# The low-rank way down from the float16 halves of x, in four column quarters, moved behind the fourth block

## The chip, the cores and the metric

One Trainium2 chip, all 8 cores, one element of the batch on each; nothing is exchanged between cores. The metric is the device time of the slowest core, in microseconds (us).

## The reference

For each batch element, with x of 512 x 2048, and r = 32 the rank of the adapter that the element's label picks:

```python
result = einsum('sd,od->so', x, weight)                  # 512 x 2048
low = einsum('sd,dr->sr', x, lora_A[label])              # way down: 512 x 32
result = result + einsum('sr,or->so', low, lora_B_w) * 0.5   # way up
# then a layer quantised to int8
w_int8, w_scale = quantise(ffn_weight)                   # by row: amax / 127, round, clip
x_int8, x_scale = quantise(result)                       # by row
out = x + (x_int8 @ w_int8.T) * x_scale * w_scale.T
```

The first layer has to be exact enough that rounding to int8 comes out as the reference's. So each float32 operand is split in two parts, high and low, and three of the four products are summed: high by high, high by low, low by high.

## The kernel before, in words

Everything is transposed, with the features in the partitions. The 2048 rows of `weight` are 16 blocks of 128; y, the result of the first layer, is made block by block, with 16 chunks of the contraction each, so 48 products of 128x128 by 128x512. The blocks' order of work is written out by hand in each engine's program.

- Blocks 0 to 2 (`EARLY` = 3) use parts in fp32r, `early_high` and `early_low` of x, `w_early` of w: x needs no scaling for that. Blocks 0 and 1 run as x arrives (`first_products`), block 2 behind them (`early_products`, line 822).
- Blocks 3 to 15 use float16 halves. x is multiplied by a power of two for each row (`x_factors` line 579, `x_scale` 591, eight pieces of two chunks, on VectorE), then split into `x_halves` (`x_high` 404 on ScalarE, `x_low` 595 on VectorE). Each w block gets one factor: ScalarE takes a sum of |w| (`w_sum` 423), GpSimd a maximum over partitions (`w_over_partitions` 356), VectorE makes the factor (`w_scales` 604), ScalarE the high half (`w_high` 428), VectorE the low one (`w_low` 614). Blocks 3 and 4 are interleaved by hand (`by_x_high` 856, `by_x_low` 870); from block 5 on `products` (876) does a block in one go. Blocks 13 to 15 are done by halves of the columns, the first halves of all three first; a block, or a half of one, is a unit.
- The way down (`lora_down` 896) multiplies a, spread over 128 columns (`a_stack`, made by ScalarE in line 467 and VectorE's `a_low` 619), by `early_high` and `early_low`: 32 products in fp32r, ahead of block 2. Then ScalarE copies the sum (478), TensorE spreads it (`spread_low` 904), ScalarE (484) and VectorE (`stack_low` 625) split it again, and for the float16 blocks VectorE scales it (`scale_low` 632). The way up (`lora_up` 889) is one product at the end of each unit; `early_up` (909) holds those of units 0 and 1, within block 2. `b_high` (417) and `b_low` (561) split its weights.
- When a unit is done, its sum leaves PSUM: units 0 to 2 by `take_early` (638) on VectorE; then `take_y` (432) on ScalarE writes |y| into one of two banks (`abs_ps`) and y to SBUF, and `y_largest` (643) on VectorE keeps the running maximum in `y_tops`. Four banks hold the sums; `low_ps`, `spread_ps` and the two of `abs_ps` are the other four. The two of `abs_ps` first hold the sums that give x's factors.
- Beside blocks 5 and up the second layer's weight is made int8: `w2_largest` 653 (VectorE), a maximum over partitions on GpSimd, `w2_scales` 659 (VectorE), `round_w2` 444 (ScalarE). VectorE's loop (line 750) does for each k: `w_low(k)`, `b_low(k)`, `y_largest`, `w2_largest`, `w_scales(k + 1)`, `w2_scales`.
- The loads are issued by SyncE (SP) in a fixed order: w(3), w(4), w2(0), w2(1), w(5), w(6), w(7), then w2 and w in turn. `load_w` (287) waits until the place of w(k) is free, `load_w2` (293) for w2(0) until `low_done` (its place holds `a_stack`) and until block 2's w and b have been split. A wait of SP holds all loads behind it.
- At the end `out_unit` (926) makes the 16 tiles of the output, and `finish` (696) scales them.

Of the kernel before, what the change touches and what calls it, by code (L numbers as in the profile page):

```python
# [48 lines left out]
def build_program(nc, T, D, R, L):  # L49
# [28 lines left out]
    BANKS = 4  # L78
    RESULTS = 8
# [19 lines left out]
    with ExitStack() as ctx:  # L99
# [27 lines left out]
        a_stack = at("a_stack", [P, C, QUADS, R], F32R, at_w2_raw)  # L127
# [15 lines left out]
        sum_parts = at("sum_parts", [P, T], BF16, at_w2_scale + 3 * K)  # L143
        unscale = at("unscale", [P, T], F32, at_w2_scale + 4 * K)
# [53 lines left out]
        early_used = sem("early_used")  # L198
        a_high_ready = sem("a_high_ready")
# [57 lines left out]

        def unit_bank(u):
            return banks[u % BANKS][:, 0:units[u][2]]

# [16 lines left out]
        def _(sp):  # L277
# [61 lines left out]
        def _(pool):  # L339
# [31 lines left out]

            for k in range(EARLY, LAG + 1):
                w_over_partitions(k)
# [19 lines left out]
        def _(act):  # L393
# [23 lines left out]
            def b_high(k):  # L417
                if k >= B_SLOTS:
                    act.wait_ge(y_done, k - B_SLOTS + 1)
                scale = {} if k < EARLY else {"scale": w_factor[:, k:k + 1]}  # L420
                copy(b_stack[:, k % B_SLOTS, :], b_rows(k), ACT.Copy, **scale).then_inc(b_high_ready, 1)
# [10 lines left out]
            def take_y(u):  # L432
                k, first, n = units[u]
                if u >= 2:
                    act.wait_ge(y_tops_ready, u - 1)
                if u < EARLY:
                    act.wait_ge(y_early_taken, u + 1)
                    copy(abs_ps[u % 2][:, 0:n], y[:, k, first:first + n], ACT.Abs).then_inc(y_abs_ready, 1)
                else:
                    act.wait_ge(y_done, u + 1)  # L440
                    copy(abs_ps[u % 2][:, 0:n], unit_bank(u), ACT.Abs, scale=w_unscale[:, k:k + 1]).then_inc(y_abs_ready, 1)  # L441
# [25 lines left out]
            copy(a_stack[:, :, 0::2, :], a_raw[:, :].rearrange("p (c r) -> p c r", c=C).unsqueeze(2  # L467
                 ).to_broadcast([P, C, 2, R]), ACT.Copy).then_inc(a_high_ready, 1)
# [19 lines left out]
            w_high(3)  # L488
            b_high(3)
# [50 lines left out]
        def _(dve):  # L540
# [20 lines left out]
            def b_low(k):  # L561
                under, s = slice(P // 2, P), k % B_SLOTS
                b_under = b_stack[under, s, :]
# [54 lines left out]

            def a_low():
                dve.wait_ge(a_high_ready, 1)  # L620
                v.tensor_tensor(a_stack[:, :, 1::2, :], a_raw[:, :].rearrange("p (c r) -> p c r", c=C).unsqueeze(2
                                ).to_broadcast([P, C, 2, R]), a_stack[:, :, 0::2, :].bitcast(F32), ALU.subtract
                                ).then_inc(a_split, 1)
# [19 lines left out]
            def y_largest(u):  # L643
# [3 lines left out]
                if u == 0:  # L647
                    v.tensor_copy(y_tops[:, cols], abs_ps[0][:, 0:n]).then_inc(y_tops_ready, 1)
                else:
                    dve.wait_ge(y_tops_ready, u)  # L650
                    v.tensor_tensor(y_tops[:, cols], abs_ps[u % 2][:, 0:n], y_tops[:, cols], ALU.max).then_inc(y_tops_ready, 1)  # L651
# [44 lines left out]
            def finish(n):  # L696
# [5 lines left out]
                v.scalar_tensor_tensor(out=result[:, n % RESULTS, :], in0=banks[(UNITS + n) % BANKS][:, :],  # L702
# [18 lines left out]
            a_low()  # L721
# [28 lines left out]
            for k in range(LAG, NB - 1):  # L750
# [47 lines left out]
        def _(pe):  # L798
# [57 lines left out]
            def by_x_high(k, h):  # L856

                if h == 0:
                    if k >= BANKS:
                        wait_y_taken(pe, k - BANKS)  # L860
# [3 lines left out]
                for c in range(C):  # L864
                    if c % CP == 0:
                        pe.wait_ge(x_high_ready, c // CP + 1)
                    mm(banks[k % BANKS][:, :], w_halves[k - EARLY][:, h, c, :], x_halves[:, 0, c, :],  # L867
                       start=h == 0 and c == 0, stop=False)

            def by_x_low(k):  # L870
                for c in range(C):
# [125 lines left out]
```

## Time and profile before

| | us |
|---|---|
| median of 3 runs | 269.6 (269.38 to 270.18) |
| the profiled execution, device time | 270.88 |
| its span on the slowest core (6) | 268.8 |
| spans of the eight cores | 264.4 to 268.8 |
| PE (TensorE, matmuls) busy | 254.4 (95%) |
| DVE (VectorE) busy | 213.2 (79%) |
| ACT (ScalarE) busy | 145.7 (54%) |
| POOL (GpSimd) busy | 36.0 (13%) |
| chain that ended last | DVE 37%, PE 27%, DMA 12%, issue 11%, ACT 5% |

The profiled execution is one run with the profiler on; the span is from its first to its last instruction, and the device time has some 2 us around it. Busy time of PE holds its pipelined ends: successive matmuls of 512 columns start 0.216 us apart and are shown as 0.38 long. A clock of 1.00 is 2.4 GHz on TensorE, 0.5 is 1.2 GHz.

### The profile page before, as it was taken

How to read it: one execution, taken by the hardware profiler on the slowest of the kernel's cores; microseconds unless marked ns; L12 is line 12 of the kernel's file. 1: busy time of each engine (PE TensorE's matmuls, PEld its weight loads, DVE VectorE, ACT ScalarE, POOL GpSimd, SP SyncE). 2: the span in 40 equal slices, each digit the busy share in tenths (PEclk: the TensorE clock that was granted, in tenths of full speed). 3: DMA queues.
4: the chain of work that ended last, by engine and by line, in shares of the span. 5: the costliest groups of instructions: out<-in, count | busy, mean ns of one | idle time of the engine just before them, and what ended most of it. 6: DMA issues, size and time to landing. Idle time of an engine off the chain costs nothing.

```text
span 268.8 us, 3274 instructions; the slowest of 8 cores (264.4 to 268.8 us)
## 1 busy us (share of the span) xinstructions
PE 254.4 (95%) x1286; PEld 142.3 (53%) x1286; DVE 213.2 (79%) x244; ACT 145.7 (54%) x154; POOL 36.0 (13%) x47
## 2 busy tenths in 40 slices
PE   8999899999999499999999999996999999999994
PEld 3467568764444134444444444784898444444441
DVE  1555578599875999999999999999679899889443
ACT  2696854794507857767866957855317262222000
POOL 0030000000000322211212312211010106420000
PEclk9999999999999979999999999997999999999999
DMA  6999445059054186586586577514214639997322
GB/s 67 306 331 281 177 132 199 2 140 317 23 171 163 20 302 185 170 291 191 182 273 208 182 254 208 197 77 158 88 71 156 154 161 229 233 281 233 119 78 78
DMA packets 11326, 47.65 MB, mean 177 GB/s; under 512 B 1392, under 2 KB 1520, under 8 KB 7472
## 3 DMA queue, kind: packets, MB, share of 16 engines
q1 hardware_dynamic: 9792, 43.00, 50.2%
q0 software_dynamic: 1232, 2.36, 5.1%
q10 hardware_dynamic: 288, 2.10, 2.4%
q8 instruction: 10, 0.16, 0.2%
q14 instruction: 4, 0.03, 0.1%
HBM read 43.25 MB, written 4.19 MB: 176 GB/s over the span
## 4 chain that ended last, share of the span: by engine, by line
DVE 37%; PE 27%; DMA 12%; issue 11%; ACT 5%; SPq 4%; POOL 3%; DVEq 0%; ACTq 0%
PE bank L937 20%; DVE w_halves L616 10%; DVE w_part L656 9%; DMA x_raw<-xt 7%; DMA w_raw<-w 6%; DVE w_inverse L664 4%; DVE y_tops L651 3%; POOL w_scale L363 3%; PE low_ps L900 3%; DVE w_bytes L668 3%; SPq L285 2%; DVE x_raw L592 2%; SPq L280 2%; DVE b_stack L568 1%; PE bank L883 1%
## 5 line engine op out<-in xcount | busy, mean ns | idle before, releaser
L883 PE MATMUL bank<-x_halves,w_halves 128*128 128x512 f16 (+1 forms) x224 | 76.3, 340 | 7.0 <-DVE w_halves L616 7.0
L885 PE MATMUL bank<-x_halves,w_halves 128*128 128x512 f16 (+1 forms) x224 | 76.3, 341 | 0.0
L884 PE MATMUL bank<-x_halves,w_halves 128*128 128x512 f16 (+1 forms) x224 | 76.1, 340 | 0.0
L937 PE MATMUL bank<-w_ints,y_ints 128*128 128x512 bf16 x256 | 55.8, 379 | 0.0
L447 ACT ACTIVATE w_ints<-w_bytes 128x2048 bf16<-128x2048 int8 x16 | 30.4, 1900 | 25.0 <-DVE w_bytes L668 25.0
L937 PEld LDWEIGHTS bank<-w_ints,y_ints 128*128 128x128 bf16 x256 | 24.9, 98 | 29.6
L430 ACT ACTIVATE w_halves<-w_raw,w_factor 128x2048 f16<-128x2048 f32 x13 | 26.0, 2001 | 23.8 <-DVE w_factor L612 23.8
L668 DVE TENSOR_TENSOR w_bytes<-w_raw,w_inverse 128x2048 int8<-128x2048 f32 x16 | 36.7, 2292 | 0.6
L656 DVE TENSOR_REDUCE w_part<-w_raw 128x128 f32<-128x2048 f32 x16 | 36.4, 2277 | 0.1
L883 PEld LDWEIGHTS bank<-x_halves,w_halves 128*128 128x128 f16 x224 | 22.3, 99 | 25.6 <-issue 10.4
L885 PEld LDWEIGHTS bank<-x_halves,w_halves 128*128 128x128 f16 x224 | 22.2, 99 | 16.9 <-issue 0.7
L884 PEld LDWEIGHTS bank<-x_halves,w_halves 128*128 128x128 f16 x224 | 22.4, 100 | 16.0 <-issue 0.8
L616 DVE SCALAR_TENSOR_TENSOR w_halves<-w_raw,w_factor,w_halves 128x2048 f16<-128x2048 f32 x13 | 30.5, 2345 | 0.0
L425 ACT ACTIVATE w_ints<-w_raw 128x2048 bf16<-128x2048 f32 x11 | 21.0, 1909 | 16.1 <-DMA w_raw<-w 16.1
L358 POOL PARTITION_ALL_REDUCE w_all<-w_top x13 | 14.4, 1106 | 106.8 <-ACT w_ints L425 62.8
L363 POOL PARTITION_ALL_REDUCE w_scale<-w_part x16 | 11.4, 710 | 67.1 <-DVE w_part L656 67.1
L702 DVE SCALAR_TENSOR_TENSOR result<-bank,y_scale,w_scale 128x512 f32<-128x512 f32 x16 | 11.8, 748 | 10.6 <-PE bank L937 10.6
L664 DVE RECIPROCAL w_inverse<-w_scale 128x128 f32<-128x128 f32 x16 | 15.3, 953 | 0.6
L547 DVE TENSOR_TENSOR early_low<-x_raw,early_high 128x1024 fp32r<-128x1024 f32 (+1 forms) x10 | 10.1, 1012 | 6.4 <-ACT early_high L399 6.4
L867 PE MATMUL bank<-x_halves,w_halves 128*128 128x512 f16 x64 | 14.2, 379 | 0.0
L441 ACT ACTIVATE abs_ps<-bank,w_unscale 128x512 f32<-128x512 f32 (+1 forms) x16 | 9.0, 565 | 9.3 <-PE bank L893 8.4
L552 DVE TENSOR_TENSOR w_early<-w_raw,w_early 128x512 fp32r<-128x512 f32 x8 | 5.5, 691 | 9.8 <-ACT w_early L410 9.8
(94 smaller groups left out, 291.1 us busy)
## 6 DMA issues: line engine op xcount, KB each, us to landing
w_raw<-w SPq DMA_DIRECT2D x14, 1024.0 KB, 5.0
w_raw<-w SPq DMA_DIRECT2D x13, 1088.0 KB, 6.3
out<-result SPq DMA_DIRECT2D x16, 256.0 KB, 3.3
x_raw<-xt SPq DMA_DIRECT2D x6, 512.0 KB, 10.9
x_again<-x SPq DMA_DIRECT2D x4, 512.0 KB, 7.6
w_raw<-w ACTq DMA_DIRECT2D x2, 1024.0 KB, 7.8
result<-x POOLq DMA_DIRECT2D x8, 256.0 KB, 8.1
w_raw<-w SPq DMA_DIRECT2D x6, 256.0 KB, 8.6
```

Of the source, the lines that this page charges most:

```text
L363: nc.gpsimd.partition_all_reduce(w2_scale[:, j * P:(j + 1) * P], w2_part[:, j % 2, :], P, bass.bass_isa.ReduceOp.max).then_inc(w2_top_read ...
L425: copy(scratch(k), w_block(k).rearrange("p (c n) -> p c n", c=C), ACT.Abs, accum_out=w_top[:, k:k + 1]).then_inc(w_top_ready, 1)
L430: copy(half(k, 0), w_block(k), ACT.Copy, scale=w_factor[:, k:k + 1]).then_inc(w_high_ready, 1)
L447: copy(w2_ints[:, q, :, m * P:(m + 1) * P].rearrange("p (c l) n -> p c l n", l=2), w2_bytes[:, :, :, :].rearrange("p c n l -> p c l n"), A ...
L616: v.scalar_tensor_tensor(out=half(k, 1), in0=w_block(k), scalar=w_factor[:, k:k + 1], in1=half(k, 0), op0=ALU.mult, op1=ALU.subtract).then ...
L656: v.tensor_reduce(w2_part[:, j % 2, :], w2_raw[:, at, :, :, :].rearrange("p c n l -> p n c l"), AX_XY, ALU.max, apply_absolute_value=True) ...
L664: step(v.reciprocal(w2_inverse[:, j % 2, :], scale))
L668: v.tensor_tensor(w2_bytes[:, :, :, :], w2_raw[:, j % RAW_SLOTS, :, :, :], w2_inverse[:, j % 2, :].unsqueeze(1).unsqueeze(3).to_broadcast( ...
L883: mm(bank, wh[:, c, :], x_halves[:, 0, c, cols], start=c == 0, stop=False)
L884: mm(bank, wh[:, c, :], x_halves[:, 1, c, cols], start=False, stop=False)
L885: mm(bank, wl[:, c, :], x_halves[:, 0, c, cols], start=False, stop=False)
L937: last = mm(bank[:, :], y_ints[:, c, t * P:(t + 1) * P], w2_ints[:, q, c, :], start=c == 0, stop=c == C - 1)
```

## The change

- `lora_down` now multiplies float16 halves of a (`a_over`, `a_under`, 32 columns a chunk) by the float16 halves of x. The four products of a chunk (high and low of a by high and low of x) go each to its own 32 partitions of `low_ps`: 64 products. It runs behind block 3, between the parts of block 4.
- a gets a factor of its own for that: ScalarE sums |a|, GpSimd takes the maximum, VectorE's `a_scales` makes the factor; ScalarE and VectorE then split a. The inverse comes back in `low_factor`, when `low_ps` is copied.
- The way up of units 0 to 4 follows behind the way down. Units 0 to 2 use `low_early`, made by `unscale_low`; the others `low_stack` as it is. `early_up` now has three units.
- Units 0 to 4 all hold their banks until then, so a fifth is needed: `sums_ps` (one of `abs_ps`). Up to unit 5, |y| has the other bank alone.
- w2(0) no longer waits, w2(1) waits for block 2's w alone. `w_sum(6)` on ScalarE goes behind the first three |y|. VectorE's order between blocks 3 and 6 is new.

```diff
@@ bank_of, abs_of
+        def bank_of(u):
+            return sums_ps if u == FIFTH else banks[(u if u < FIFTH else u - 1) % BANKS]
+        def last_in_bank(u):
+            return u - BANKS - 1 if u <= FIFTH + BANKS else u - BANKS
+        def abs_of(u):
+            return abs_ps[1 if u <= FIFTH else u % 2][:, 0:units[u][2]]
@@ SyncE, load_w2
-                if j == 0:
-                    sp.wait_ge(low_done, 1)
+                if j == 1:
                     sp.wait_ge(w_low_ready, w_count(EARLY - 1))
-                    sp.wait_ge(b_ready, EARLY)
@@ GpSimd
+            pool.wait_ge(a_top_ready, 1)
+            nc.gpsimd.partition_all_reduce(a_all[:, :], a_top[:, :], P, bass.bass_isa.ReduceOp.max).then_inc(a_all_ready, 1)
@@ ScalarE, take_y
-                if u >= 2:
-                    act.wait_ge(y_tops_ready, u - 1)
+                if u > 0:
+                    act.wait_ge(y_tops_ready, u if u <= FIFTH + 1 else u - 1)
@@ ScalarE, order
-            copy(a_stack[:, :, 0::2, :], a_raw[:, :].rearrange("p (c r) -> p c r", c=C).unsqueeze(2
-                 ).to_broadcast([P, C, 2, R]), ACT.Copy).then_inc(a_high_ready, 1)
+            copy(a_over[:, :, :], a_raw[:, :].rearrange("p (c r) -> p c r", c=C), ACT.Abs, accum_out=a_top[:, :]
+                 ).then_inc(a_top_ready, 1)
...
             b_high(2)
+            act.wait_ge(a_factor_ready, 1)
+            copy(a_over[:, :, :], a_raw[:, :].rearrange("p (c r) -> p c r", c=C), ACT.Copy, scale=a_factor[:, :]
+                 ).then_inc(a_high_ready, 1)
             x_high(0)
-            act.wait_ge(low_done, 1)
-            copy(low_parts[:, :], low_ps[:, :], ACT.Copy, scale=LORA_SCALING / 2).then_inc(low_copied, 1)
+            act.wait_ge(early_used, TOGETHER)
+            w_sum(3)
             x_high(1)
             x_high(2)
-            act.wait_ge(early_used, TOGETHER)
-            w_sum(3)
-            act.wait_ge(low_spread, 1)
-            copy(low_stack[:, :], spread_ps[:, :], ACT.Copy).then_inc(low_high_ready, 1)
+            w_high(3)
+            b_high(3)
             x_high(3)
             x_high(4)
             x_high(5)
-            w_high(3)
-            b_high(3)
...
             w_high(5)
+            act.wait_ge(low_done, 1)
+            copy(low_parts[:, :], low_ps[:, :], ACT.Copy, scale=low_factor[:, :]).then_inc(low_copied, 1)
+            act.wait_ge(low_spread, 1)
+            copy(low_stack[:, :], spread_ps[:, :], ACT.Copy).then_inc(low_high_ready, 1)
             b_high(5)
-            w_sum(6)
             taken = 0
             while taken < done_with[LAG - SLOTS]:
                 take_y(taken)
                 taken += 1
+            w_sum(6)
@@ VectorE, new functions
+            def a_scales():
+                dve.wait_ge(a_all_ready, 1)
+                step(v.tensor_scalar(a_power[:, :].bitcast(I32), a_all[:, :].bitcast(I32), EXPONENT_BITS, None,
+                                     ALU.bitwise_and))
+                step.settle()
+                step(v.tensor_scalar(a_unscale[:, :], a_power[:, :], W_FLOOR, 1.0 / TOP, ALU.max, ALU.mult))
+                step.settle()
+                step(v.reciprocal(a_factor[:, :], a_unscale[:, :]))
+                v.tensor_scalar(low_factor[:, :], a_unscale[:, :], LORA_SCALING, None, ALU.mult).then_inc(a_factor_ready, 1)
+            def unscale_low():
+                dve.wait_ge(low_stack_ready, 1)
+                v.tensor_tensor(low_early[:, :], low_stack[:, :].bitcast(F32), unscale[:, :], ALU.mult
+                                ).then_inc(low_stack_ready, 1)
@@ VectorE, order
-            a_low()
+            a_scales()
             x_factors()
             x_scale(0)
             x_scale(1)
             x_scale(2)
             early_w_low(2)
-            x_scale(3)
-            stack_low()
-            x_scale(4)
-            x_scale(5)
             w_scales(3)
             b_low(2)
-            x_scale(6)
-            x_scale(7)
+            for n in range(3, PIECES):
+                x_scale(n)
             w_low(3)
             b_low(3)
             x_low(0)
-            take_early(0)
+            x_low(1)
             w_scales(4)
-            scale_low()
-            for n in range(1, PIECES):
+            a_low()
+            for n in range(2, PIECES):
                 x_low(n)
-            w_scales(5)
             w_low(4)
             b_low(4)
             x_unscales()
+            w_scales(5)
+            w_low(5)
+            stack_low()
+            unscale_low()
+            b_low(5)
+            take_early(0)
             take_early(1)
             take_early(2)
             seen = 0
-            for k in range(LAG, NB - 1):
+            while seen < EARLY:
+                y_largest(seen)
+                seen += 1
+            w2_largest(0)
+            w_scales(6)
+            w2_scales(0)
+            for k in range(LAG + 1, NB - 1):
@@ TensorE
             def lora_down():
                 pe.wait_ge(a_split, 1)
                 for c in range(C):
-                    for part in (early_high, early_low):
-                        last = mm(low_ps[:, :], a_stack[:, c, :, :].rearrange("p a r -> p (a r)"), part[:, c, :],
-                                  start=c == 0 and part is early_high, stop=c == C - 1 and part is early_low)
+                    for n, (part, h) in enumerate(((a_over, 0), (a_under, 0), (a_over, 1), (a_under, 1))):
+                        last = mm(low_ps[n * QUAD:(n + 1) * QUAD, :], part[:, c, :], x_halves[:, h, c, :],
+                                  start=c == 0, stop=c == C - 1)
...
-            lora_down()
-            early_products(2, {1: turn_unscales, 4: spread_low, 13: early_up})
-            lora_up(2)
+            early_products(2, {5: turn_unscales})
             by_x_high(3, 0)
             by_x_high(3, 1)
+            by_x_low(3, range(0, 4))
             by_x_high(4, 0)
-            by_x_low(3)
+            by_x_low(3, range(4, C))
+            lora_down()
+            by_x_low(4, range(0, C), {10: spread_low})
+            by_x_high(4, 1, {12: early_up})
             lora_up(3)
-            by_x_low(4)
-            by_x_high(4, 1)
             lora_up(4)
```

## Rows read from the trace of the kernel before

**Rows 1.** Waits of core 6: who waited for whom; us in total, times, longest.
```profile
PE bank L883 <- DVE w_halves L616: 7.0, 2, 4.4
```

**Rows 2.** Timeline of PE; start us, us, engine, line, operation.
```profile
89.77 0.59 PE L893 MATMUL bank<-low_stack,b_stack 128*128 128x512 f32 x1
94.74 0.38 PE L883 MATMUL bank<-x_halves,w_halves 128*128 128x512 f16 x1 [4.38 <-DVE w_halves L616]
```

**Rows 3.** Chain that ended last; start us, us, what.
```profile
92.25 2.35 DVE w_halves L616
...
102.19 2.34 DVE w_halves L616
...
181.72 2.36 DVE w_halves L616
184.07 0.14 issue
184.21 0.27 PE bank L883
```

**Rows 4.** Timeline of DVE, 36 to 84 us.
```profile
36.31 1.23 DVE L621 TENSOR_TENSOR a_stack<-a_raw,a_stack 128x1024 fp32r<-128x1024 f32 x1
37.45 0.69 DVE L582 TENSOR_SCALAR unscale<-abs_ps 128x512 int32<-128x512 int32 x1
...
39.09 3.50 DVE L592 TENSOR_TENSOR x_raw<-x_raw,factor 128x1024 f32<-128x1024 f32 x3
42.51 2.28 DVE L558 TENSOR_TENSOR w_early<-w_third,w_early 128x2048 fp32r<-128x2048 f32 x1
44.71 1.22 DVE L592 TENSOR_TENSOR x_raw<-x_raw,factor 128x1024 f32<-128x1024 f32 x1
50.08 1.39 DVE L629 TENSOR_TENSOR low_stack<-spread_ps,low_stack 32x512 fp32r<-32x512 f32 x2 [4.15 <-ACT low_stack L484]
...
62.68 8.03 DVE L597 TENSOR_TENSOR x_halves<-x_raw,x_halves 128x1024 f16<-128x1024 f32 x7
71.51 0.15 DVE L607 TENSOR_SCALAR w_power<-w_all 128x1 int32<-128x1 int32 x1 [0.79 <-POOL w_all L358]
...
74.91 1.29 DVE L641 TENSOR_TENSOR y<-bank,factor 128x512 f32<-128x512 f32 x2
...
83.46 0.69 DVE L648 COPY y_tops<-abs_ps 128x512 f32<-128x512 f32 x1 [4.62 <-ACT abs_ps L438]
```

**Rows 5.** Timeline of ACT: |w| of blocks 3 and 6.
```profile
47.57 1.90 ACT L425 ACTIVATE w_halves<-w_raw 128x2048 f16<-128x2048 f32 x1
49.37 0.19 ACT L425 ACTIVATION_READ_ACCUMULATOR w_halves<-w_raw 128x1 f32 x1
...
80.94 1.91 ACT L425 ACTIVATE w_ints<-w_raw 128x2048 bf16<-128x2048 f32 x1 [6.56 <-DMA w_raw<-w]
```

**Rows 6.** Timeline of PE: way down, its follower, and a third of block 4.
```profile
37.59 0.50 PE L900 MATMUL low_ps<-early_high,a_stack 128*128 128x512 f32 x1 [0.48 <-DVE a_stack L621]
...
44.98 0.39 PE L826 MATMUL bank<-early_high,w_early 128*128 128x512 f32 x1
...
72.44 3.63 PE L874 MATMUL bank<-x_halves,w_halves 128*128 128x512 f16 x16
75.90 3.62 PE L867 MATMUL bank<-x_halves,w_halves 128*128 128x512 f16 x16
```

**Rows 7.** Timeline of PE: products of 32 columns, and what follows them.
```profile
19.90 0.40 PE L841 MATMUL abs_ps<-x_abs,ones 128*32 128x512 bf16 x4
20.23 1.21 PE L810 MATMUL bank<-early_high,w_early 128*128 128x512 f32 x4
...
33.29 0.61 PE L841 MATMUL abs_ps<-x_abs,ones 128*32 128x512 bf16 x8
33.84 1.19 PE L810 MATMUL bank<-early_high,w_early 128*128 128x512 f32 x4
```

**Rows 8.** Timeline of POOL: the first and the longest reduction of a column.
```profile
49.70 0.38 POOL L358 PARTITION_ALL_REDUCE w_all<-w_top  x1 [33.09 <-ACT w_halves L425]
...
92.69 2.12 POOL L358 PARTITION_ALL_REDUCE w_all<-w_top  x1 [3.94 <-ACT w_ints L425]
```

**Rows 9.** DMA issues: w(3); w(3) and w(4); w(5); w(6): KB each, median us to landing.
```profile
w_raw<-w SPq DMA_DIRECT2D x1, 1088.0 KB, 7.5
w_raw<-w SPq DMA_DIRECT2D x2, 1088.0 KB, 8.8
w_raw<-w SPq DMA_DIRECT2D x1, 1088.0 KB, 9.2
w_raw<-w SPq DMA_DIRECT2D x1, 1088.0 KB, 6.2
```

**Rows 10.** Stretches of core 6: busy time (x instructions), granted clock, DMA share, GB/s.
```profile
core 6: us, PE busy (x) PEld busy (x) DVE busy (x) ACT busy (x) POOL busy (x), PEclk, DMA share, GB/s
92.00:94.00 2.00, 0.00 (x0) 0.00 (x0) 2.00 (x2) 2.00 (x3) 1.31 (x1) 1.00 0.46 66
95.00:99.00 4.00, 4.00 (x13) 1.52 (x12) 3.50 (x7) 1.17 (x2) 0.71 (x1) 0.59 0.96 302
```

More of the change, by code:

```diff
@@ L148, in build_program @@
         b_third = at("b_third", [P, P], F32, small[0])
+        b_zeroth = at("b_zeroth", [P, P], F32R, small[0] + 512)
+        a_over = at("a_over", [P, C, R], F16, small[0] + K)
         y_tops = little("y_tops", [P, T], F32)
@@ L151, in build_program @@
         ident = little("ident", [P, P], F32)
+        a_top = little("a_top", [P, 1], F32)
+        a_all, a_power, a_unscale, a_factor, low_factor = (
+            at(name, [P, 1], F32, at_w2_scale + 352 + 32 * n)
+            for n, name in enumerate(("a_all", "a_power", "a_unscale", "a_factor", "low_factor")))
         w_top = little("w_top", [P, NB], F32)
@@ L198, in build_program @@
         early_used = sem("early_used")
+        a_top_ready = sem("a_top_ready")
+        a_all_ready = sem("a_all_ready")
+        a_factor_ready = sem("a_factor_ready")
         a_high_ready = sem("a_high_ready")
@@ L256, in half, with b_place @@
             return w_halves[(k - EARLY) % SLOTS][:, h, :, :].rearrange("p c n -> p (c n)")
+        def bank_of(u):
+            return sums_ps if u == FIFTH else banks[(u if u < FIFTH else u - 1) % BANKS]
         def unit_bank(u):
-            return banks[u % BANKS][:, 0:units[u][2]]
+            return bank_of(u)[:, 0:units[u][2]]
+        def last_in_bank(u):
+            return u - BANKS - 1 if u <= FIFTH + BANKS else u - BANKS
+        def abs_of(u):
+            return abs_ps[1 if u <= FIFTH else u % 2][:, 0:units[u][2]]
+        def b_place(k):
+            return b_zeroth[:, :] if k == 0 else b_stack[:, k % B_SLOTS, :]
         def scratch(k):
@@ L417, in b_high @@
             def b_high(k):
-                if k >= B_SLOTS:
+                if k > B_SLOTS:
                     act.wait_ge(y_done, k - B_SLOTS + 1)
                 scale = {} if k < EARLY else {"scale": w_factor[:, k:k + 1]}
-                copy(b_stack[:, k % B_SLOTS, :], b_rows(k), ACT.Copy, **scale).then_inc(b_high_ready, 1)
+                copy(b_place(k), b_rows(k), ACT.Copy, **scale).then_inc(b_high_ready, 1)
             def w_sum(k):
@@ L433, in take_y @@
                 k, first, n = units[u]
-                if u >= 2:
-                    act.wait_ge(y_tops_ready, u - 1)
+                if u > 0:
+                    act.wait_ge(y_tops_ready, u if u <= FIFTH + 1 else u - 1)
                 if u < EARLY:
                     act.wait_ge(y_early_taken, u + 1)
-                    copy(abs_ps[u % 2][:, 0:n], y[:, k, first:first + n], ACT.Abs).then_inc(y_abs_ready, 1)
+                    copy(abs_of(u), y[:, k, first:first + n], ACT.Abs).then_inc(y_abs_ready, 1)
                 else:
                     act.wait_ge(y_done, u + 1)
-                    copy(abs_ps[u % 2][:, 0:n], unit_bank(u), ACT.Abs, scale=w_unscale[:, k:k + 1]).then_inc(y_abs_ready, 1)
+                    copy(abs_of(u), unit_bank(u), ACT.Abs, scale=w_unscale[:, k:k + 1]).then_inc(y_abs_ready, 1)
                     copy(y[:, k, first:first + n], unit_bank(u), ACT.Copy, scale=w_unscale[:, k:k + 1]).then_inc(y_taken, 1)
@@ L561, in b_low @@
             def b_low(k):
-                under, s = slice(P // 2, P), k % B_SLOTS
-                b_under = b_stack[under, s, :]
+                under = slice(P // 2, P)
+                b_under = b_place(k)[under, :]
                 dve.wait_ge(b_high_ready, k + 1)
@@ L701, in finish @@
                     dve.wait_ge(result_stored[n % RESULTS], DMA * (n // RESULTS))
-                v.scalar_tensor_tensor(out=result[:, n % RESULTS, :], in0=banks[(UNITS + n) % BANKS][:, :],
+                v.scalar_tensor_tensor(out=result[:, n % RESULTS, :], in0=bank_of(UNITS + n)[:, :],
                                        scalar=y_scale[:, t:t + 1], in1=w2_scale[:, cols], op0=ALU.mult, op1=ALU.mult
@@ L854, in turn_unscales, with by_x_high @@
                 last.then_inc(unscale_turned, 1)
-            def by_x_high(k, h):
+            def by_x_high(k, h, between=None):
                 if h == 0:
-                    if k >= BANKS:
-                        wait_y_taken(pe, k - BANKS)
                     pe.wait_ge(w_high_ready, w_count(k))
@@ L866, in by_x_high, with by_x_low @@
                         pe.wait_ge(x_high_ready, c // CP + 1)
[L867 to L871, printed above, removed]
+                    mm(unit_bank(k), w_halves[k - EARLY][:, h, c, :], x_halves[:, 0, c, :], start=h == 0 and c == 0, stop=False)
+                    if between and c in between:
+                        between[c]()
+            def by_x_low(k, chunks, between=None):
+                for c in chunks:
                     if c % CP == 0:
                         pe.wait_ge(x_low_ready, c // CP + 1)
-                    mm(banks[k % BANKS][:, :], w_halves[k - EARLY][:, 0, c, :], x_halves[:, 1, c, :], start=False, stop=False)
+                    mm(unit_bank(k), w_halves[k - EARLY][:, 0, c, :], x_halves[:, 1, c, :], start=False, stop=False)
+                    if between and c in between:
+                        between[c]()
             def products(u, between=None):
@@ L891, in lora_up @@
                 pe.wait_ge(b_ready, k + 1)
-                pe.wait_ge(low_stack_ready, 1 if k < EARLY else 2)
-                mm(unit_bank(u), b_stack[:, k % B_SLOTS, :], low_stack[:, first:first + n], start=False, stop=True
+                pe.wait_ge(low_stack_ready, 2 if k < EARLY else 1)
+                low = low_early if k < EARLY else low_stack
+                mm(unit_bank(u), b_place(k), low[:, first:first + n], start=False, stop=True
                    ).then_inc(y_done, 1)
@@ L927, in out_unit @@
                 q, t = out_units[n]
-                bank = banks[(UNITS + n) % BANKS]
+                bank = bank_of(UNITS + n)
                 if n < BANKS:
```

20 lines of the change are left out of this document (10 added, 10 removed).

## The prediction

> **What bounds the kernel now.** I read the waits first. Over the whole span TensorE (PE) waits 7.0 us for VectorE's (DVE) second halves of the w blocks, in two pieces, the longer 4.4 us [rows 1]. Its timeline places that one: block 5's way up is issued at 89.77, block 6 begins at 94.74 [rows 2]. The other lies before block 15, at 181.7 to 184.2. The chain of waits says what lies between: from 92.25 to 181.72 the end hangs on DVE alone, one `w_low` every 9.94 us (102.19 - 92.25), and TensorE takes over at 184.21 [rows 3]. TensorE needs 48 x 0.216 + 0.23 = 10.6 us for a block, so it falls behind DVE in blocks 6 to 12, and catches up in blocks 13 and 14, which it does by halves (half the columns, half the time). So two statements carry everything: (a) the start of block 15 is DVE's, and comes 89.5 us after DVE's `w_low(6)`; (b) TensorE time saved before block 6 helps only where it makes DVE reach `w_low(6)` earlier. My milestone M is the end of `w_low(6)`, now 92.25 + 2.35 = 94.60.
>
> Before M, DVE works without a gap worth the name from 36.3, but for three waits: 4.15 us at 45.9 for the low rank's way down, 0.8 us at 70.7, and 4.62 us at 78.9 for the first |y| [rows 4]. The last is a DMA in disguise: ScalarE (ACT) has `w_sum(6)` ahead of that |y|, and waits 6.56 us for w(6) [rows 5], whose load is issued only behind `b_low(4)`, at 74.75.
>
> **The change, step by step**, on core 6, in us of its trace.
>
> *Way down.* It removes 32 fp32r products: 44.98 - 37.59 = 7.4 us of TensorE [rows 6], and DVE's 4.15 us wait. It adds 64 products of 32 columns, four to a chunk. Eight of that form took 33.84 - 33.29 = 0.55 us until the next product, and four alone 20.23 - 19.90 = 0.33 [rows 7]: a further four cost 0.22, so sixteen fours are 16 x 0.22 + 0.1 = 3.6 us. The other bound is no overlap: 64 x 0.216 = 13.8. The rows are of this very form, so I take 3.6. On M the 13.8 is priced in a rival.
>
> The Trainium skill ("TensorE: Matmul & The Clock Gate", table in "Why this matters for your kernels") gives three 32-column products at once a speed-up of 2.38, not 3; with four at the same efficiency, my estimate from that page would be 64 x 0.216 / 3.2 = 4.3 us, 0.7 later than by the rows. These rows show the full four.
>
> *a's factor.* ACT's copy of `a` (1.04 us) becomes |a| with a sum (a quarter of w_sum's elements: under 0.8 us), then a POOL reduction and four one-column steps. |a| ends at about 33.9, POOL takes 0.38 [rows 8] (2.12 at most), DVE comes there at 36.3: hidden, with 0.3 us to spare even at 2.12. DVE's `a_low` (1.23) there is replaced by about 0.65 of small steps: `x_factors` starts at 36.95, not 37.45, and ACT's second small copy (0.6) fits before x_scale(0).
>
> *DVE, to x_low.* 36.95 + 1.64 + 3.42 (three x_scale) + 2.20 (`early_w_low(2)`) = 44.2 [rows 4]. Then, new, `w_scales(3)`. It needs w(3), issued at 35.22, landed 7.5 later [rows 9] = 42.7; ACT |w| 1.80 + 0.19 [rows 5], POOL 0.5: 45.3. **DVE waits 1.1 us.** This wait is new: `w_sum(3)` began at 47.57 and w(3) had 4.9 us of slack. And behind it in the DMA queues now stands w2(0), which the change issues at 36 instead of 54.7. Bounds for w(3)'s landing: 6.2 (a load alone), 7.5 (now, a pair), 9.2 (behind a pair [rows 9]). The pair's mean is 8.8, so its second took 10.1 against 7.5: mostly in order, so I add only 0.3.
> Then `w_scales(3)` 0.5, `b_low(2)` 0.3, five x_scale 5.7, `w_low(3)` and `b_low(3)` 2.75, two x_low 2.3, `w_scales(4)` 0.5, `a_low` 0.6, six x_low 6.9 (1.147 each): 45.3 + 19.5 = 64.9. `w_low(4)`, `b_low(4)`, x_unscales, `w_scales(5)`: 68.4. b_low(4) falls at 67.7, not 74.7: load_w(6) goes 7 us earlier and lands at 74, off the path. w(5) goes at 54.6 with w2(0), w2(1) out of its way, and takes 6.2, not 9.2.
>
> *TensorE.* Block 2 goes from 37.1 to 48.8 (its 48 products 10.9, unscales 0.8). Block 3 is then paced by ACT's x_high, the last at 53.7, and by `w_low(3)` at 54.2; block 4's first part by `w_high(4)` at 59.4 (w_factor 57.4 + 1.99); the rest of `by_x_low(3)` by x_low(7), to 65.4. All that TensorE saved is lost here; DVE decides. Then the serial part, all TensorE: way down 3.6 (69.0), 11 products 2.4, `spread_low` 0.9, 5 products 1.1, 13 products 2.8 [3.46 for 16, rows 6], first way up 0.2: **y_done(1) at 76.4**. The small chain beside it (low_parts behind `w_high(5)` at 70.4, spread, stack_low 1.42, unscale_low 0.6) is ready at about 75.0, hidden with 1.2 to spare; without that cover it costs its excess one for one.
>
> *To M.* DVE: three take_early 1.9: 78.3. From y_largest(0) to M it now takes 94.60 - 83.46 = 11.1. Units 0 to 5 share one |y| bank now, so y_largest(1) and (2) each wait for ACT's |y| (0.60 + 0.1) where two banks hid it: +1.3. `w_sum(6)` behind those |y| ends at 83, w2_largest(0) as late: hidden. M = 78.3 + 11.1 + 1.3 = 90.7, 3.9 earlier. Off go 0.3 for w2(0) and 0.4 for some eight handoffs of 0.05 that I did not count: **3.2 us**. TensorE ends block 5 at 88.3, so it still waits for M, 2.4 us instead of 4.4.
>
> *After M.* DVE's period holds, so block 15 starts 3.2 earlier. The half-clock stretch after the stall before block 6 (0.59 in 95 to 99 [rows 10]), if it goes, is absorbed before block 15. The tail moves as one.
>
> Cost at nothing: POOL's extra reduction; `w_sum(6)` behind the |y|; the fifth bank.
>
> **Sum.** The profiled execution took 270.88 (span 268.8); less 3.2, 267.7. The median of the runs is 269.6, 1.3 lower, and the sum comes off it likewise: **266.4**. Other cores, with DVE's `a_low` at 34.1 to 36.0 and no late w(3), gain 2 to 4; core 6 stays among the last.
>
> **Rivals.**
> A. *w2(0) shares with w(3)* (slower). If the three loads get equal shares, w(3) lands with the last: the second of the pair at 10.1, plus 1.09 MB at 302 GB/s [rows 10] 3.6, at most 13.7, so 48.9, and DVE waits 7.3, not 1.4. The sum becomes 3.2 - 5.9 = -2.7: 272.3. It decides from a landing 3.2 later than my 43.0 (46.2). For it: w(5) took 9.2 behind two others. Against: 7.5 and 10.1 are an order. Chance 0.10, with 0.03 of that only partway.
> B. *The clock falls in the paced stretch.* TensorE would be under half busy from 49.9 to 54.2. In 92 to 94 it was idle and in 95 to 99 was granted 0.59; that is 1.2 GHz in most of it. A like stretch costs 1.7 (0.41 x 4 us) on the serial part: 268.1. Against: it is never idle for 2 us there, and where it was idle for 4 us the fall was as long. Chance 0.15.
> C. *The quarters don't overlap* (the change doesn't do what it says): 10.2 on M, 3.2 - 10.2: 276.6. Rows 7 speak against. The Trainium skill ("TensorEngine Tiling (Array Packing)", "Key Properties") says that a change of tiling mode drains TensorE; the 0.11 more of a first four is all that rows 7 can hold of it. Chance 0.05.
> D. *w(3) is early* (6.2 as alone, or the slowest core is one where it lands in time): no wait, 3.2 + 1.4: 265.0. Chance 0.12.
> Forecast: 0.58.
>
> **Numbers.** About 0.3% (0.8 us) is what a measurement of this kernel can tell from no change. Forecast and D are faster, so is B but for a fifth of it: 0.82. Same (268.8 to 270.4): 0.03 of B, A partway: 0.07. Slower: the rest of A, C, and some of what I haven't seen: 0.11. Range: D's 265.0 less 0.5 for handoffs below; upward through B and part of A, to 268.9.
>
> **What would show it.** Right: no products of line 900's old form; 64 of 32 columns in 3.5 to 4.5 us near 65; DVE idle 1 to 2 us before `w_scales(3)`; TensorE's wait before block 6 at 2 to 3 us and M near 91; `w_low` still every 9.94 us; the wait before block 15 longer than 2.5 us. Wrong: quarters that start one after another; w(3) landing past 46; DVE's wait on |y| or on POOL in place of the one removed; or a tail that does not move with M.

## The result and the profile after

The changed kernel takes 269.2 us (median of 20 runs; the kernel before 270.4 in 20 runs beside it): ratio 0.9958, interval 0.9941 to 0.9975, so 1.1 us faster. On a second chip the ratio was 0.9948 (0.9933 to 0.9962). Forecast were 3.2 us. The direction held, the size was a third of it.

In some runs a part of the cores has a granted clock of 0.93 or less on average and takes some 5% longer or more: those runs, and in the profiles those cores, are left out of all that follows.

On the slowest core (now core 1), who waited for whom, for PE and for the way up's weights (us in total, times, longest):

```profile
PE bank L929 <- DVE w_halves L644: 7.0, 2, 4.3
...
ACT b_stack L446 <- PE bank L940: 3.8, 1, 3.8
...
DVE b_stack L596 <- ACT b_stack L446: 2.0, 1, 2.0
```

The first answers to [rows 1]: the same 7.0 us, but the two pieces have changed places, 2.7 before block 6 and 4.3 before block 15 (on five of the eight cores the sum is only 5.3 to 5.7). The others are new; no term of the sum had them. The timeline of PE shows the new way down as forecast, four products at once, sixteen times, and the wait before block 6 [rows 2]:

```profile
65.32 0.39 PE L948 MATMUL low_ps<-x_halves,a_over 128*32 128x512 f16 x1
65.33 0.39 PE L948 MATMUL low_ps<-x_halves,a_under 128*32 128x512 f16 x1
65.33 0.39 PE L948 MATMUL low_ps<-x_halves,a_over 128*32 128x512 f16 x1
65.33 0.39 PE L948 MATMUL low_ps<-x_halves,a_under 128*32 128x512 f16 x1
65.55 0.38 PE L948 MATMUL low_ps<-x_halves,a_over 128*32 128x512 f16 x1
...
68.89 2.55 PE L918 MATMUL abs_ps<-x_halves,w_halves 128*128 128x512 f16 x11
...
91.70 0.38 PE L929 MATMUL bank<-x_halves,w_halves 128*128 128x512 f16 x1 [2.69 <-DVE w_halves L644]
```

68.89 - 65.32 = 3.57 us for 64 products. DVE's timeline, against [rows 4]:

```profile
36.71 0.68 DVE L610 TENSOR_SCALAR unscale<-abs_ps 128x512 int32<-128x512 int32 x1
...
44.94 0.15 DVE L635 TENSOR_SCALAR w_power<-w_all 128x1 int32<-128x1 int32 x1 [0.90 <-POOL w_all L381]
...
64.47 2.34 DVE L644 SCALAR_TENSOR_TENSOR w_halves<-w_raw,w_factor,w_halves 128x2048 f16<-128x2048 f32 x1
...
74.39 0.69 DVE L673 TENSOR_TENSOR low_early<-low_stack,unscale 128x512 fp32r<-128x512 f32 x1
77.12 0.35 DVE L596 SCALAR_TENSOR_TENSOR b_stack<-w_raw,w_factor,b_stack 64x128 fp32r<-64x128 f32 x1 [2.03 <-ACT b_stack L446]
77.50 1.88 DVE L679 TENSOR_TENSOR y<-bank,factor 128x512 f32<-128x512 f32 x3
79.31 0.68 DVE L686 COPY y_tops<-abs_ps 128x512 f32<-128x512 f32 x1
80.65 0.69 DVE L689 TENSOR_TENSOR y_tops<-abs_ps,y_tops 128x512 f32<-128x512 f32 x1 [0.67 <-ACT abs_ps L463]
82.01 0.69 DVE L689 TENSOR_TENSOR y_tops<-abs_ps,y_tops 128x512 f32<-128x512 f32 x1 [0.67 <-ACT abs_ps L463]
...
89.21 2.34 DVE L644 SCALAR_TENSOR_TENSOR w_halves<-w_raw,w_factor,w_halves 128x2048 f16<-128x2048 f32 x1
...
99.15 2.35 DVE L644 SCALAR_TENSOR_TENSOR w_halves<-w_raw,w_factor,w_halves 128x2048 f16<-128x2048 f32 x1
```

The step from `w_low(6)` to `w_low(7)` is still 9.94 us (99.15 - 89.21). The chain that ended last shows where the 2.03 us before `b_low(5)` come from (start us, us, what):

```profile
76.18 0.48 PE bank L940 x2
...
76.68 0.41 ACT b_stack L446
...
77.12 0.03 DVE b_stack L596
...
77.50 1.88 DVE y L679 x3
```

`b_high(5)` puts its weights where those of block 1 lie (four places, of which block 0's has moved out), so it waits for the *second* way up (`if k > B_SLOTS: act.wait_ge(y_done, ...)`). Before the change that way up had been done at 53; now it comes at 76.6. And DVE has `b_low(5)` ahead of `take_early(0)`.

**The measure for all that follows.** Cores start apart: `x_factors` begins at 35.2 to 37.5 us before and at 33.8 to 36.7 in the changed kernel. So each core is measured from the start of its own `x_factors` to the start of its own `w_low(6)`, read from DVE's timeline of each core; I call it the way to block 6. From there to the start of `w_low(15)` it is 89.5 us on every core read here. What is left, from there to the end of the span, I call the tail.

| way to block 6, us | core 0 | 1 | 2 | 3 | 4 | 5 | 6 | 7 | mean |
|---|---|---|---|---|---|---|---|---|---|
| before | 52.9 | 54.2 | 54.8 | 53.3 | 53.4 | 53.1 | 54.8 | 53.2 | 53.7 |
| changed | 51.8 | 52.5 | 51.9 | 52.7 | 51.9 | 52.6 | 51.9 | 52.3 | 52.2 |

The tail is not one length. TensorE waits again before block 15, and where its granted clock falls behind that wait, the tail is 86.7 to 88.4 us; where it doesn't, 85.4 to 85.9 (all profiles, experiments too). Behind 4.3 us of waiting on core 1 of the changed kernel it is 87.8, on core 6 before the change 87.1:

```profile
181.16 0.37 PE L929 MATMUL bank<-x_halves,w_halves 128*128 128x256 f16 x1 [4.32 <-DVE w_halves L644]
```

```profile
core 1: us, PE busy (x) PEld busy (x) DVE busy (x) ACT busy (x) POOL busy (x), PEclk, DMA share, GB/s
181.00:185.00 4.00, 3.84 (x19) 2.77 (x20) 3.58 (x5) 1.26 (x4) 0.59 (x1) 0.50 0.47 199
...
core 6: us, PE busy (x) PEld busy (x) DVE busy (x) ACT busy (x) POOL busy (x), PEclk, DMA share, GB/s
184.00:188.00 4.00, 3.79 (x20) 2.79 (x21) 3.63 (x5) 1.31 (x4) 0.55 (x1) 0.57 0.49 205
```

The mean tail of the eight cores is 86.9 before and 87.1 in the changed kernel.

The forecast had for core 6 its 54.80 before, and (91.4 - 2.35) - 36.95 = 52.1 after. Theory 1: this way sets the end; the forecast took its "before" from a core where w(6) had come late, and left out the wait of `b_high(5)`. Rivals: the tail swallows part of it; w2(0) robs w(3); the new way down would gain but for its side costs.

### The profile page after: what moved, and what is told of

Same layout as the page of the kernel before. It is cut to its first block, busy times and chain, and to the rows that moved or that the text cites. A ratio compares the mean times of both kernels' runs of the same rounds, so it can differ in the third digit from the quotient of the medians.

```text
span 266.5 us, 3345 instructions; the slowest of 8 cores (262.8 to 266.5 us)
## 1 busy us (share of the span) xinstructions
PE 249.2 (94%) x1318; PEld 137.4 (52%) x1318; DVE 213.0 (80%) x248; ACT 146.2 (55%) x156; POOL 32.7 (12%) x48
## 4 chain that ended last, share of the span: by engine, by line
DVE 38%; PE 37%; issue 9%; DMA 7%; POOL 3%; ACT 3%; SPq 2%; DVEq 0%; ACTq 0%
PE bank L986 20%; DVE w_halves L644 10%; DVE w_part L694 9%; DMA x_raw<-xt 4%; DVE w_inverse L702 4%; DVE y_tops L689 3%; POOL w_scale L386 3%; DVE w_bytes L706 3%; DMA w_raw<-w 3%; PE abs_ps L910 2%; DVE x_raw L620 2%; PE bank L855 2%; PE bank L858 2%; PE bank L863 2%; PE bank L929 1%
## 5 line engine op out<-in xcount | busy, mean ns | idle before, releaser
L706 DVE TENSOR_TENSOR w_bytes<-w_raw,w_inverse 128x2048 int8<-128x2048 f32 x16 | 36.7, 2292 | 0.6
L381 POOL PARTITION_ALL_REDUCE w_all<-w_top x13 | 10.9, 842 | 95.9 <-ACT w_ints L450 74.0
L466 ACT ACTIVATE abs_ps<-bank,w_unscale 128x512 f32<-128x512 f32 (+1 forms) x15 | 8.4, 562 | 9.8 <-PE bank L940 9.1
L689 DVE TENSOR_TENSOR y_tops<-abs_ps,y_tops 128x512 f32<-128x512 f32 (+1 forms) x18 | 10.8, 600 | 2.3 <-ACT abs_ps L463 1.3
L424 ACT ACTIVATE early_high<-x_raw 128x1024 fp32r<-128x1024 f32 (+1 forms) x10 | 8.8, 885 | 7.0 <-DMA x_raw<-xt 7.0
```

The costliest lines, as they stand in the source:

```text
L706: v.tensor_tensor(w2_bytes[:, :, :, :], w2_raw[:, j % RAW_SLOTS, :, :, :], w2_inverse[:, j % 2, :].unsqueeze(1).unsqueeze(3).to_broadcast( ...
```

## The experiments

Ratios are to the kernel before, run beside each on the same chip.

**e1: one part of the change alone, on the kernel before.**

```diff
             b_high(5)
-            w_sum(6)
             taken = 0
             while taken < done_with[LAG - SLOTS]:
                 take_y(taken)
                 taken += 1
+            w_sum(6)
```

> The kernel before with one part of the change alone: the first three |y| on ScalarE ahead of w_sum(6). Theory 1 (what counts is the time from VectorE's x_factors to w_low(6), 53.2 to 54.8 us by core before, 51.8 to 52.7 after): y_largest(0) follows b_low(5) at once, the time falls to about 50.1 us on every core, and the kernel is 2.8 to 3.5 us faster than before, ratio 0.987 to 0.990, so faster than the changed kernel too. Rival (the tail behind block 15 takes gains back, so that VectorE's start of w_low(6) hardly counts): ratio 0.995 or more. Rival (w(6) is so late that w_scales(6) waits in its turn): the time falls by under 2 us on the cores where w(6) lands last.

Ratio **0.9859** (0.9826 to 0.9891), two to three times the gain of the whole change. (One run of 270.65 us is not in it, though no core's clock was low there; with it the means are 267.6 against 270.3, a ratio of 0.990.) The way to block 6 is 49.7 to 50.6 us, mean 49.9. DVE's timeline of its slowest core:

```profile
78.40 0.35 DVE L568 SCALAR_TENSOR_TENSOR b_stack<-w_raw,w_factor,b_stack 64x128 fp32r<-64x128 f32 x1
78.79 0.69 DVE L648 COPY y_tops<-abs_ps 128x512 f32<-128x512 f32 x1
79.58 1.49 DVE L651 TENSOR_TENSOR y_tops<-abs_ps,y_tops 128x512 f32<-128x512 f32 x2
```

The 4.62 us ahead of `y_largest(0)` [rows 4] are gone, with the old way down in place. The way fell by 3.8 on the mean of the cores, and the mean span of the cores over all runs by 3.5 (266.3 to 262.9): the end moves with `w_low(6)`, and of its rival only 0.3 us is left (the mean tail is 87.3). Two cores have 50.3 and 50.6: DVE waits 0.91 and 0.85 us there for the factor of w(5), where the others wait 0.24, and on one of them 0.47 for that of w(6). By the ratio the gain is 3.8 us, by the means of the runs 2.8 to 3.6; 2.8 to 3.5 were expected.

**e2: b_low(5) out of the way** of `take_early(0)`.

```diff
             unscale_low()
-            b_low(5)
             take_early(0)
...
             while seen < EARLY:
                 y_largest(seen)
                 seen += 1
+                if seen == 1:
+                    b_low(5)
```

> The changed kernel with b_low(5) on VectorE moved behind y_largest(0), so that take_early(0) no longer waits for ScalarE's b_high(5), which waits for the second way up. Theory 1: take_early(0) starts at y_done(1), some 1.0 us earlier against its x_factors; the time from x_factors to w_low(6) falls from 52.2 to 51.2; ratio to before 0.992 where the changed kernel has 0.996. Rival (that wait is hidden by something else in the |y| chain): the time stays at 52, ratio 0.996.

Ratio 0.9926 (0.9901 to 0.9950); 50.8 us on the cores without a late w(3), 51.85 in the changed kernel. DVE's timeline now has the first `take_early` wait for the way up itself:

```profile
74.38 0.69 DVE L673 TENSOR_TENSOR low_early<-low_stack,unscale 128x512 fp32r<-128x512 f32 x1
76.44 1.89 DVE L679 TENSOR_TENSOR y<-bank,factor 128x512 f32<-128x512 f32 x3 [1.37 <-PE bank L941]
```

So the missed wait costs 1.05 us.

**e3: two banks for |y|.**

```diff
         def abs_of(u):
-            return abs_ps[1 if u <= FIFTH else u % 2][:, 0:units[u][2]]
+            return (spread_ps if u <= FIFTH and u % 2 else abs_ps[1 if u <= FIFTH else u % 2])[:, 0:units[u][2]]
...
-                if u > 0:
-                    act.wait_ge(y_tops_ready, u if u <= FIFTH + 1 else u - 1)
+                if u >= 2:
+                    act.wait_ge(y_tops_ready, u if u == FIFTH + 1 else u - 1)
```

> The changed kernel with |y| of units 1 and 3 in spread_ps, so that two banks alternate as before the change. Theory 1 (one shared bank costs VectorE a wait of 0.67 us ahead of y_largest(1) and of y_largest(2)): from x_factors to w_low(6) 50.6 instead of 51.85 on cores without a wait for w(3); ratio 0.990 where the changed kernel has 0.995. Rival (w_sum(6) or w2(0)'s scales then come last instead): over 51.3, ratio 0.994.

50.73 us on the cores without a late w(3): the shared bank costs 1.12. A single run counts, 268.2 us, too few for a ratio. The chain of small steps on DVE has closed up:

```profile
77.40 0.68 DVE L686 COPY y_tops<-abs_ps 128x512 f32<-128x512 f32 x1
78.18 0.69 DVE L689 TENSOR_TENSOR y_tops<-spread_ps,y_tops 128x512 f32<-128x512 f32 x1
78.98 0.69 DVE L689 TENSOR_TENSOR y_tops<-abs_ps,y_tops 128x512 f32<-128x512 f32 x1
```

**e4: w2(0) held back** until `b_low(2)`.

```diff
-                if j == 1:
+                if j == 0:
+                    sp.wait_ge(b_ready, EARLY)
+                elif j == 1:
                     sp.wait_ge(w_low_ready, w_count(EARLY - 1))
```

> The changed kernel with w2(0)'s load held back until b_low(2), about 46 us, as its place in time was late before. Rival A of the prediction (w2(0) takes w(3)'s bandwidth): w(3) lands 1 us or more earlier on the cores that wait, VectorE's wait ahead of w_scales(3) goes from up to 0.9 us to 0, and the time falls by 0.2% or more. Theory 1: w(3) lands within 0.3 us of where it does, the wait stays within 0.3 us, and the ratio to before stays at 0.996.

Ratio 0.9919 (0.9891 to 0.9947). The wait ahead of `w_scales(3)` is 0.24 us on seven of eight cores and 1.01 on one; in the changed kernel, in two profiles, it was over 0.6 on eight of sixteen and at most 1.65. Here of a core without a late w(3):

```profile
42.27 0.15 DVE L637 TENSOR_SCALAR w_power<-w_all 128x1 int32<-128x1 int32 x1 [0.25 <-POOL w_all L383]
```

So rival A was true in kind, at about 0.4 us on the mean of the cores and 0.9 on the slowest of a run (266.7 to 265.8), not at its 5.9. The two ratios' intervals just overlap; I take the direction as likely, the size as rough. Holding w2(0) back does not rid every core of the wait: in this profile and the two of e7 it is over 0.5 us on 5 of 24 cores, up to 1.38, and on 26 of 56 in the seven profiles of the changed kernel and its variants that do not hold it back.

**The changed kernel again**, on the chip of e1, e2 and e4.

> The changed kernel itself, on the same chip as the others. All theories: ratio 0.994 to 0.998 to the kernel before, time from x_factors to w_low(6) 51.8 to 52.7 us on the eight cores.

0.9948; 51.85 to 53.3 us, the last with the wait of 1.65 for w(3), above the 52.7 expected.

**e5: the way down issued twice.**

```diff
                 pe.wait_ge(a_split, 1)
-                for c in range(C):
+                for c in list(range(C)) * 2:
```

> The changed kernel with the 64 products of the way down issued twice; low_ps is started afresh the second time, so the result is the same. Theory 1 (behind x_low(7) TensorE's products lie on the path that sets y_done(1), and so w_low(6), and the end): the 64 take 3.5 us again, w_low(6) comes 3.5 us later against x_factors (55.4 where 51.85 on cores without a wait for w(3)), and the span grows by the same 3.5: ratio to before 1.008. Rival (something else, ScalarE's chain or the loads, sets w_low(6), and TensorE has slack there): under 1.5 us, ratio 0.996 to 1.001.

The way to block 6 is 55.3 us on the cores without a late w(3), 3.45 more. No run counts here, so the ratio of 1.0064 says nothing; on the four cores of the profile that can be read the span from x_factors on is 232.1 us (means 267.95 - 35.9), 228.8 in the changed kernel's (264.4 - 35.6): 3.3 more. TensorE's serial part behind x_low(7) is on the path, microsecond for microsecond.

**e8: w_sum(6) ahead again**, in the changed kernel.

```diff
+            w_sum(6)
             while taken < done_with[LAG - SLOTS]:
                 take_y(taken)
                 taken += 1
-            w_sum(6)
```

> The changed kernel with its ScalarE order partly undone: w_sum(6) again ahead of the first three |y|. Theory 1 (in the changed kernel w(6) is issued at b_low(4), some 10 us before it is wanted, so the order is no longer worth much; the early load is): y_largest(0) comes 0.3 to 1.0 us later, the time from x_factors to w_low(6) 52.1 to 52.9 on cores without a wait for w(3), ratio 0.997 to 1.000. Rival (the order alone makes the changed kernel's gain, as it does in the kernel before): 3 us lost or more, ratio 1.005 or more.

No core of this profile can be read, and one run counts (269.2 us). So once more:

> The kernel of e8 (the changed kernel with w_sum(6) ahead of the first three |y|) once more, for a ratio. Theory 1 (the early load of w(6) has made the order worthless there): the time from x_factors to w_low(6) 52.1 to 52.9 on cores without a wait for w(3), ratio 0.995 to 1.000. Rival (the order makes the gain): 1.005 or more.

52.06 us on four cores, 0.2 more than the changed kernel's 51.85, and 268.6 and 268.8 us in two runs, too few for a ratio. ScalarE's timeline shows why: w(6) has long landed, and ScalarE goes from `b_high(5)` straight to |w|.

```profile
77.29 0.40 ACT L446 ACTIVATE b_stack<-w_raw,w_factor 128x128 fp32r<-128x128 f32 x1 [3.75 <-PE bank L940]
77.60 1.90 ACT L450 ACTIVATE w_ints<-w_raw 128x2048 bf16<-128x2048 f32 x1
79.40 0.19 ACT L450 ACTIVATION_READ_ACCUMULATOR w_ints<-w_raw 128x1 f32 x1
79.50 0.58 ACT L463 ACTIVATE abs_ps<-y 128x512 f32<-128x512 f32 x1
```

The change removed the wait for w(6) twice: by the order, and by issuing w(6) 7 us earlier. Either suffices; the order gives 0.2 us more on top of the early load.

**e7: all three costs taken away** from the changed kernel (the edits of e2, e3 and e4 together).

> The changed kernel with its three new costs taken away: b_low(5) behind y_largest(0), |y| of units 1 and 3 in spread_ps so that two banks alternate, and w2(0) held back. Theory 1 (1.05 + 1.3 less 0.35 for b_low(5) on VectorE, and up to 1 for w(3)): from x_factors to w_low(6) 49.7 to 50.0 us on all but one or two cores; ratio to before 0.984 to 0.988, as much as the one reordering of e1 gives on the old way down. So the new way down would be worth nothing beyond that. Rival (the new way down has a gain of its own that these costs hid): ratio below 0.982.

> The kernel of e7 (the changed kernel with b_low(5) behind y_largest(0), two |y| banks, and w2(0) held back) once more, for a ratio. Theory 1: from x_factors to w_low(6) 50.0 us, up to 51 where w(3) is late; ratio 0.984 to 0.988, as e1. Rival (the new way down has a gain of its own): below 0.982.

Two profiles: 50.0 to 50.1 us on all cores without a late w(3), and 50.3 to 51.1 on three others. No run of the first counts (its ratio on record is 0.9895); three of the second do, 267.2 us in their mean, ratio 0.9865 (0.9738 to 0.9992). The costs add up: 51.85 - 1.05 - 1.12 + 0.35 for `b_low(5)`, now on DVE's path, gives 50.0. That is what e1 has on the old way down, 49.9. On this point the interval is wide, and the way to block 6, a difference of 0.1 to 0.3, is what I rely on.

**e9: e1 and one more order.** DVE's wait of 4.15 us for the way down [rows 4], which the change removed at the price of a new structure, is filled instead.

```diff
             x_scale(3)
-            stack_low()
             x_scale(4)
             x_scale(5)
+            stack_low()
```

> The kernel before with e1's order of ScalarE, and VectorE's x_scale(4) and (5) moved ahead of stack_low, into the 4.15 us that it waits there. Theory 1 (VectorE's time from x_factors to w_low(6) sets block 15 and the end, until TensorE itself does): 2.3 us less than in e1, 47.4 to 47.8; TensorE runs on without a stall to block 15, where it waits 1 to 2 us; 2 us faster than e1, ratio 0.977 to 0.982. Rival (TensorE, without a gap from 37 to 90 us, is the bound already once e1's order is in): the time moves, the span doesn't, ratio 0.985 to 0.988.

> The kernel of e9 (the kernel before, first three |y| ahead of w_sum(6), x_scale(4) and (5) ahead of stack_low) once more, for a ratio. Theory 1: from x_factors to w_low(6) 47.5 to 48.0 us on the eight cores, TensorE waits for w_low only before block 15, some 2 us; ratio 0.970 to 0.980. Rival (TensorE was the bound already with e1's order): 0.985 to 0.988.

In both profiles the cores have 47.5 to 48.5 us, mean 47.8, 2.1 less than e1. Ratio **0.971** (0.956 to 0.986, with only two runs of the kernel before beside it, mean 270.9; to the 270.4 of the first result it would be 0.973); the four runs that count are 262.5 to 263.6 us (mean 263.1), and no core in them spans over 261.6. DVE's timeline on one of these, and PE's only wait for `w_low` there:

```profile
44.08 2.36 DVE L592 TENSOR_TENSOR x_raw<-x_raw,factor 128x1024 f32<-128x1024 f32 x2
48.35 1.40 DVE L629 TENSOR_TENSOR low_stack<-spread_ps,low_stack 32x512 fp32r<-32x512 f32 x2 [1.91 <-ACT low_stack L484]
```

```profile
PE bank L883 <- DVE w_halves L616: 1.6, 1, 1.6
```

The wait is down from 4.15 to 1.91, PE's from 7.0 in two pieces to 1.6 in one (up to 2.6 on other cores). Both orders need no new buffer, load or factor, and beat both kernels. But the way explains only 2.1 of the 3.8 us by which the mean span is shorter than e1's (259.1 and 262.9), and the ratio is better than expected. Another 1.3 is the tail: it is 85.4 to 85.7 us on six of the eight cores and 87.1 and 87.3 on two, mean 85.9 against 87.3 in e1, as TensorE's clock did not fall behind block 15's wait on the six. In the four microseconds for which core 1 above shows 19 products, the core shown here has 35:

```profile
175.00:179.00 4.00, 3.79 (x35) 3.44 (x36) 3.63 (x5) 1.32 (x4) 0.54 (x1) 1.00 0.49 199
```

The second move alone, and on the new way down, was not run.

## Why the prediction was wrong

Its forecast in spans of the slowest core was 268.8 - 3.2 = 265.6. Over all runs that count the slowest core's span is 268.2 before (9 runs of the second chip) and 266.7 after (18 runs of the first, 6 of the second alike). Both ends missed: 0.6 at the start and 1.1 at the end are the 1.7 us between 3.2 and 1.5; the time itself moved by 1.1 to 1.4. In the profiled run the end missed by 0.9 (266.5 on core 1): the way to block 6 was 0.4 longer than forecast, the tail 0.75 longer than core 6's, and `x_factors` started 0.2 earlier. So the steps that failed are the base, which was too slow a core (2), and three sizes behind the change: a wait put at nothing (1), the wait for w(3) on the slowest core (3) and the tail (4).

1. **The wait that took the place of another was not looked for: "To M. DVE: three take_early 1.9: 78.3", from y_done(1) at 76.4.** y_done(1) came as forecast (the two ways up issued at 76.2 on core 1). But `b_low(5)`, which the sum had put ahead, waits for `b_high(5)`, and that for y_done(2). It cost 1.05 us (e2). The line of code was there: moving a way up moves all that waits for its place. That the way still came out at 52.5 us on core 1, for a forecast of 52.1, is luck: y_largest(0) began 42.6 us behind `x_factors` and not 41.35, but from there to `w_low(6)` it took 9.9 us where the sum had charged 10.75, its 0.7 for w2(0) and uncounted handoffs among them.
2. **The base: "Other cores ... gain 2 to 4; core 6 stays among the last."** The profiled core had a late w(6), and its DVE waited 4.62 us for |y| (3.25 on the core with the shortest way); five of the eight cores had 53.4 us or less, where core 6 had 54.80. The other traces were in hand. Measured on the mean core the way fell by 1.5, not by the 2.7 of the forecast on core 6. For spans the rest came as forecast: `x_factors` starts some 0.5 earlier by `a_low`'s place, and the mean span fell by 1.9 (266.3 to 264.4). The slowest core got 1.5 of it: w(3) is late just on some, and the tail was longer where the clock fell longer.
3. **w(3) behind w2(0), term 0.3, and the wait of 1.1 us.** In kind right; the wait was 0.24 on half the cores and up to 1.65 on others. On core 1 it was 0.9 where 1.4 were charged. The slowest core bears it (e4).
4. **After M: "The tail moves as one."** The half-clock stretch of [rows 10] did go on core 1. But TensorE then came to block 15 earlier, waited 4.3 us there, and its clock was at 0.50 for the four microseconds behind that wait, where core 6 had 0.57 before; the tail grew by 0.75. The mean tail grew by only 0.2, so this is a cost of the slowest core. e9 shows the other side: 1.3 us less of tail, which no sum here had.

What held: the 64 products (3.57 for 3.6, so rival C is out). The Trainium skill ("TensorEngine Tiling (Array Packing)", "Key Properties") says that a change of tiling mode drains TensorE; in this trace that has no room beyond 0.1 us, as the next full product starts 0.32 after the last four, where fours follow each other by 0.21. The speed-up with four is 64 x 0.216 / 3.57 = 3.9. The Trainium skill ("TensorE: Matmul & The Clock Gate", table in "Why this matters for your kernels") has 2.38 with three; the 4.3 us estimated from it came out 0.7 too long. The one bank for |y| cost 1.12 (forecast 1.3). `x_low(7)`, the paced block 3 and the wait for `w_high(4)` came within 0.5 us of their forecast. The period of 9.94 held. Rival B did not come: the granted clock in the paced stretch stayed at 1.00 on all eight cores. B had TensorE under half busy there; on core 1 it had 17 products in 5 us, where 23 ran before the change (columns as in [rows 10]):

```profile
core 1: us, PE busy (x) PEld busy (x) DVE busy (x) ACT busy (x) POOL busy (x), PEclk, DMA share, GB/s
49.00:54.00 5.00, 3.98 (x17) 1.07 (x16) 4.97 (x5) 5.00 (x6) 0.00 (x0) 1.00 0.16 66
54.00:60.00 6.00, 5.23 (x24) 2.18 (x25) 5.90 (x10) 3.95 (x5) 0.46 (x1) 1.00 0.53 188
```

**Where the large change's gain went.** It took 7.4 us of products and a wait of 4.15 away, and a wait of 4.62 for a late load. It put in 3.6 us of products on a path that TensorE now has alone, 2.2 us of new waits and up to 1.4 for w(3). The kernel before had the 4.62 only because one ScalarE instruction stood ahead of three others: e1 takes it alone and has the whole of what e7 can get. The new way down by itself, on top of that, is worth nothing that these runs can see. What separates e7 from e1 in mechanism was not isolated further.

## What to carry to other kernels

Before a large rearrangement, ask of each wait on the path whether the instruction it waits for only stands behind another that waits: two small moves gave 2.7 to 2.9% (the interval is 1.4 to 4.4, and a part comes from the clock in the tail), the new structure 0.4 to 0.5%. When several cores run the same program, take each term of the sum from all of them, measured from a common point, and not from the slowest core of one execution, whose late loads belong to that execution. A wait that is merely moved can still change the time, by where TensorE's clock falls behind it. When a result is moved back in time, list all that waits for its semaphore count, the reuse of buffers too.

## What the runs showed of the hardware

Four products of 32 columns, each with its own quarter of the output's partitions, start within 0.01 us of each other and follow at 0.21 us a four, over 64 of them. And the clock: on core 1 of the changed kernel a PE stall of 2.69 us before block 6 was followed by no fall in 92 to 97 us. On core 3 of the same run the same stall, also 2.69, was followed by 0.62 and 14 products in 4 us; in the first 5 us behind it three of the eight cores had 1.00 and five 0.66 to 0.70. Why the one or the other comes, no run here shows. Behind block 15's wait, 4 us at 0.50 let 19 products of 256 columns start, 4 us at 1.00 let 35.

```profile
core 1: us, PE busy (x) PEld busy (x) DVE busy (x) ACT busy (x) POOL busy (x), PEclk, DMA share, GB/s
92.00:97.00 5.00, 5.00 (x25) 2.24 (x24) 4.47 (x8) 2.93 (x3) 0.71 (x1) 1.00 0.90 329
...
core 3: us, PE busy (x) PEld busy (x) DVE busy (x) ACT busy (x) POOL busy (x), PEclk, DMA share, GB/s
91.80:95.80 4.00, 4.00 (x14) 1.51 (x12) 3.50 (x7) 1.97 (x3) 0.71 (x1) 0.62 0.93 289
```
